# Two neighbouring steps of a graph walk share one PSUM bank, and DVE adds them when both are done

**Trace summary.** The page is one execution under the profiler, slowest core; times in us unless marked ns, Lnnn a source line. Parts: engine busy times, 40 slices in busy tenths (PEclk is TensorE's granted clock), DMA queues, the critical chain, the costliest instruction groups (busy, mean ns, idle before and its releaser), DMA issues.

```text
span 6947.5 us, 86195 instructions
## 1 busy us (share of the span) xinstructions
PE 4716.2 (68%) x22799; PEld 3488.8 (50%) x22800; DVE 3837.8 (55%) x9627; ACT 1751.8 (25%) x3490; POOL 4040.7 (58%) x3827
## 2 busy tenths in 40 slices
PE   8999489999956555554555555537898885655554
PEld 7889257777734333332333333326777773333332
DVE  6666465555536555555444444477667663554454
ACT  4555024444410000001111111115555550000000
POOL 0000466666636666664555555529989984666665
PEclk9999699999978677776767766768999997766666
DMA  6888355555633333333555555535777773333333
GB/s 244 327 353 331 123 163 202 197 196 196 203 112 100 110 111 112 109 112 124 187 186 182 188 187 183 189 130 199 247 247 251 248 240 108 98 104 102 105 104 97
DMA packets 402847, 1216.64 MB, mean 175 GB/s; under 512 B 128626, under 2 KB 204892, under 8 KB 351509
## 3 DMA queue, kind: packets, MB, share of 16 engines
q1 hardware_dynamic: 247893, 783.55, 30.8%
q0 software_dynamic: 154560, 428.42, 21.5%
HBM read 623.34 MB, written 588.32 MB: 174 GB/s over the span
## 4 chain that ended last, share of the span: by engine, by line
PE 44%; another core or an unknown queue 18%; issue 13%; DVE 10%; DVEq 5%; DMA 4%; SPq 2%; POOL 2%; ACT 0%; ACTq 0%; POOLq 0%
PE ps L1741 15%; PE ps L1765 7%; PE ps L1933 6%; PE ps L1699 5%; PE ps L1681 4%; DVEq L1024 4%; DMA ring<-rows_dram 3%; PE ps L1869 2%; DVE X L1072 2%; POOL ring_r L750 1%; DVE A L1072 1%; PE ps L1914 1%; POOL ring L746 1%; DVE S L1243 1%
## 5 line engine op out<-in xcount | busy, mean ns | idle before, releaser
L720 POOL DMA_INDIRECT ring<-table,idx x2202 | 2106.1, 956 | 1218.7 <-issue 487.7
L1741 PE MATMUL ps<-ring,W 128*128 128x256 f32 x2936 | 989.9, 460 | 493.8 <-DVE A L1072 335.1
L1741 PEld LDWEIGHTS ps<-ring,W 128*128 128x128 f32 x2936 | 601.7, 225 | 792.7 <-issue 376.2
L1741 PE MATMUL ps<-ring,A 128*128 128x256 f32 x1468 | 503.7, 489 | 357.1 <-DVE X L1072 323.2
L1072 DVE TENSOR_TENSOR X<-X,ps 128x256 f32 x1660 | 683.8, 412 | 8.4 <-PE ps L1741 5.6
L1252 DVE TENSOR_TENSOR A<-A,ps 128x528 f32<-128x528 f32 x416 | 286.8, 703 | 660.1 <-remote 513.0
L1933 PE MATMUL ps<-W_r,work_r 128*128 128x512 f32 x1960 | 618.1, 398 | 0.0
L732 POOL DMA_INDIRECT ring<-gat_table,ix x416 | 417.6, 1004 | 340.5 <-DVE ix L1267 181.1
L1059 DVE TENSOR_SCALAR W<-iota,srcf,norm 128x128 f32<-128x128 f32 x830 | 292.9, 354 | 557.4 <-remote 342.4
L1059 DVE TENSOR_SCALAR W<-iota,dloc,norm 128x128 f32<-128x128 f32 x830 | 293.5, 355 | 553.5 <-PE ps L1741 414.2
L1059 DVE TENSOR_SCALAR A<-iota,dloc,norm 128x128 f32<-128x128 f32 x830 | 293.8, 355 | 533.4 <-remote 354.0
(11 more groups left out here) (313 smaller groups left out, 9309.2 us busy)
## 6 DMA issues: line engine op xcount, KB each, us to landing
ring<-rows_dram SPq DMA_DIRECT2D x208, 528.0 KB, 5.2
table<-A SPq DMA_DIRECT2D x50, 2048.0 KB, 9.7
table<-A SPq DMA_DIRECT2D x98, 1024.0 KB
table<-X SPq DMA_DIRECT2D x48, 2048.0 KB, 10.6
table<-A SPq DMA_DIRECT2D x49, 1280.0 KB, 5.5
table<-W SPq DMA_DIRECT2D x49, 1280.0 KB, 8.3
rows_dram<-ring SPq DMA_DIRECT2D x52, 1056.0 KB
rows_dram<-A SPq DMA_DIRECT2D x52, 1056.0 KB
```

The source lines that it names most:

```text
L720: pool.indirect_dma_start(out=f_ring[:, m % NR, :], out_offset=None, in_=src, in_offset=bass.IndirectOffsetOnAxis(ap=idx[:, EDGES + m:EDGE ...
L1741: pe.matmul(ps[:, n % banks, 0:D], marks_[:, n % G, :], rows, start=True, stop=True).then_inc(wk.step_done, 1)
```

**Timings so far.**

| what | value |
|---|---|
| median of three runs | 6948.81 us (6944.09 to 6959.68) |
| profiled execution, own time | 6949.64 us |
| its span in the profile | 6947.5 us |
| PE busy over the span | 4716.2 us (68%) |
| GpSimd (POOL) busy | 4040.7 us (58%) |
| DVE busy | 3837.8 us (55%) |
| first walk, 1150 to 1985 us: PE, DVE, POOL busy | 749.8, 417.7, 494.5 us of 835 |
| second walk, 2160 to 3140 us: PE, DVE, POOL busy | 534.0, 517.5, 641.9 us of 980 |
| third walk, 5960 to 6933 us: PE, DVE, POOL busy | 525.0, 486.9, 636.5 us of 973 |

**Task.**

```python
h_all = einsum('ni,rio->nro', h, weight)             # one row per node and relation
msg = h_all[edge_src, rel_type] * norm               # gather, one row per edge
agg = segment_sum(msg, edge_dst, num_segments=n)     # sum over the edges of a node
x = layernorm(x + relu(agg))
```

**Patch.** Step n's product no longer goes to the first half of bank n % banks but to one half of a bank that it shares with its neighbour: even steps take the first 256 columns, odd steps the last 256. DVE's wait before step n's mark and addition is now for both products of the pair. PE waits for a free slot only at an even step, for both additions of the pair that had the bank before. With the same banks as before the slots are six in the first walk and eight in the others. The additions stay as they were, one per step, 128x256.

```diff
--- before.py
+++ after.py
@@ -312,6 +312,14 @@
         W_AT = {step: n for n, step in enumerate(W_STEPS)}
         W_TICK = [[W_AT[step] for step in (("pair", g), ("inner", g - EDGES)) if step in W_AT] for g in range(TILES)]
         assert len(W_STEPS) == STEPS
+
+        def slot_of(n, banks):
+
+            return ps[:, n // 2 % banks, n % 2 * D:(n % 2 + 1) * D]
+
+        def pair_done(n):
+
+            return min(n // 2 * 2 + 2, STEPS)
 
         def column(n):
             kind, m = W_STEPS[n]
@@ -1063,13 +1071,13 @@
                     window = window_of[0]
                     if n + 1 < STEPS:
                         window_of[0] = register_of(walk_win, column(n + 1), NW1 - 1)
-                    dve.wait_ge(wk.step_done, n + 1)
+                    dve.wait_ge(wk.step_done, pair_done(n))
                     if n + G < STEPS:
                         mark(n + G)
                     if n:
                         dve.wait_ge(wk.added, n)
                     a = acc_[:, bass.ds(window, 1), :].squeeze(1)
-                    dve.tensor_tensor(a, a, ps[:, n % banks, 0:D], ALU.add).then_inc(wk.added, 1)
+                    dve.tensor_tensor(a, a, slot_of(n, banks), ALU.add).then_inc(wk.added, 1)
 
                 for n in range(G):
                     mark(n)
@@ -1736,9 +1744,9 @@
                     else:
                         pe.wait_ge(got[m % NR], wk.inner_arrived(m))
                         rows = f_ring[:, m % NR, :]
-                    if n >= banks:
-                        pe.wait_ge(wk.added, n - banks + 1)
-                    pe.matmul(ps[:, n % banks, 0:D], marks_[:, n % G, :], rows, start=True, stop=True).then_inc(wk.step_done, 1)
+                    if n % 2 == 0 and n >= 2 * banks:
+                        pe.wait_ge(wk.added, n - 2 * banks + 2)
+                    pe.matmul(slot_of(n, banks), marks_[:, n % G, :], rows, start=True, stop=True).then_inc(wk.step_done, 1)
 
             def fused_products(wk):
                 def turn_row(p):
```

**Effect.** The edit hardly moved the run time (-0.33%).

| | before | after |
|---|---|---|
| median | 6951.7 us (6944.09 to 6959.91, 10 runs) | 6929.07 us (6913.47 to 6945.09, 10 runs) |
| ratio | | 0.9967, 95% interval 0.9959 to 0.9975 |
| profiled execution, own time / span | 6949.64 / 6947.5 us | 6920.43 / 6918.3 us |

The change made the kernel 22.6 us faster, 0.33%. The forecast was 2.8 us faster, and the time lies 0.9 us under the range.

A forecast was written before the change was run, and what follows sets the result against it. The prediction took gathers to bound walks two and three and PE to be mostly busy in walk one. Terms of 0 to 5 us for each later walk, 3 us for walk one and no delay gave about -3 us: 6946 us, between 6930 and 6962.

The forecast's parts named there:

- gathers set the pace there: Walks two and three: GpSimd's gathers are the limit; 968 us of the third walk's 973 us stretch is gathers and idle before them.
- four slots drain faster than they fill: Walks two and three: DVE's addition, 0.41 us, and about as much for the mark take less than a gather's 1.25 us.
- 0 to 5 us a walk: Gain given to each of walks two and three, where about 28 us of GpSimd's waits for the product could shrink.
- 58 us of PE's waits for an addition before 1150 us: Walk one's early part: six slots remove some of these 58 us, most of which is again rows arriving.
- the whole first walk 3 us: Gain given to walk one: six slots remove at most 10.7 us in 10 waits, and some of 58 us before 1150.
- the delay of the pair: An even step's addition, and DVE's mark and row work behind it, waits for the odd step; claimed off the path.
- about -3 us: The prediction's sum of its terms over all three walks, with a forecast time of 6946 us.
- way to the other side: Late DVE stalls PE some 0.3 us in 100 steps of each walk: 6975 us; slower by over 0.2% had 0.14.

**Why the prediction was wrong.**

**The main cause.** The kernel became 22.6 us faster (ratio 0.9967, 0.9959 to 0.9975), and most of it came from the first 144 steps of each of the three walks: 7.3, 6.4 and 7.2 us in the traces, 20.9 us in all. A slot is the place in PSUM that holds one step's product until DVE has added it; the change made eight of four (six of three in the first walk). In these steps PE loads eight register entries every eighth step on a kept tile, 1.92 us a time, and sends no new product meanwhile. DVE adds a sum every 0.59 us, so four slots run dry during the load and PE's restart (in the third walk 1.52 us between two additions, three slots in the first walk up to 2.50 us); with eight they don't, and with six the gap is 1.05 us at most at the loads ahead of steps 32 to 48. Step 49's product, which lets GpSimd gather on, comes some 6 us earlier (longest wait of GpSimd 33.4 us before, 27.5 us after in the third walk).

Three runs bear this out. With pairs in these steps alone the kernel took 0.24% less, with pairs everywhere else alone 0.04% less, within its interval of no change. With eight whole banks in the third walk and no pairs its first 144 steps took 159.5 us, with pairs 159.8 us, before 167.0 us: the depth makes the gain. With the loads cut to one a walk (later reused tiles then read the places of the first eight) these steps of the kernel before took 20.1 us less.

**How much of it hangs on the loads.** Not all. With the loads cut in both kernels, the pairs still saved these steps 8.6 us (487.8 to 479.3 us), so some 12 of the 20.9 us hang on the loads. A part of the rest shows in the traces: from some 10 to about 80 us after a walk's first addition the granted clock was 0.5 (1.2 GHz), and PE started the products of the steps 0.85 us apart, more slowly than DVE adds them. With the loads cut and four slots the additions of steps 24 to 28 of the second walk came 0.81, 0.85, 1.06, 0.65 and 0.71 us after the ones before them; with eight slots 0.59, 0.59, 0.91, 0.63 and 0.59 us. How the 8.6 us divide is open.

**Right: the bodies of walks two and three.** The prediction said that gathers set the pace there, at 1.25 us each, that four slots drain faster than they fill, and gave 0 to 5 us a walk. From step 144 on these walks moved by +1.7 and -0.8 us, so the time was not bound by the slots there.

**The step that failed: "four slots drain faster than they fill", taken for the whole walk.** It was worked out from one stretch, 5960 to 6933 us, in which nearly every step needs a new gather. In the first 144 steps, 508 us over the three walks (171.2 + 169.7 + 167.0), this does not hold: from about step 18 to step 48 the rows are there already, DVE and PE set the pace, and GpSimd waits for PE. The prediction had no term for these steps in walks two and three; for the first walk it named 58 us of PE's waits for an addition before 1150 us and put most of them down to rows arriving. Its term for them was in effect nothing, and they gave 20.9 us. The trace of the kernel before held the hint: of GpSimd's 472.6 us of waits for a product over all walks, these steps had 155.0 us, and the stretch that the sum used had 64.8 us.

**Too small: the rest of the first walk.** The prediction gave the whole first walk 3 us, from the 10.7 us in which PE waited for an addition. From step 144 on it took 1031.0, 1035.1, 1035.4 and 1033.4 us in four kernels without pairs there, and 1021.7, 1022.9, 1021.4 and 1026.6 us in four with pairs, some 10 us less. Over this stretch PE's waits before the steps' products fell by 30.4 us (41.9 to 11.5), of them 15.6 us by waits named after an addition (19.0 to 3.4), and 28.8 us more came before the gate's products. Whether the other waits that went also hung on a slot isn't shown. Writing the row data that the gate's products need one tick earlier cut their wait by 12 us and left the time as it was; 51.7 us of it remained, and what sets the pace there stays open.

**Right about the delay of the pair.** It was forecast to stay off the path. It is there, 2.2 to 2.9 us at step 16, when rows still arrive one by one, and is more than made up by step 48.

**Two sums of the prediction.** Its "about -3 us" is the first walk's 3 us with the other two walks at nothing; the middle of its own 0 to 5 us for each would have given 8 us less than before. Its way to the other side, 0.3 us in 100 steps of each of three walks, comes to 90 us and not to the 26 us that 6975 us stands for. That PE stalls behind a late DVE in the heads or the later bodies did not show in the times.

**Why DVE must wait for both products at all.** The Trainium skill, "PSUM — Partial Sum Buffer", under "PSUM bank collisions raise a hardware error", has two engines that use one bank at the same time as an error; no run here shows it, as no kernel here let PE write a bank of sums that DVE was reading.

**What to carry to other kernels.**

Cut a loop into its stretches before pricing a buffer: where the producer stops now and then (here for a register load) the buffer must hold what the consumer takes during that stop and the restart. Here the load began at 5874.40 us and DVE had its next product at 5877.33 us; 2.93 us at 0.59 us each are some 5 sums, an estimate, and four ran dry where eight did not. A mean over a long stretch hides a short one in which other engines set the pace, and one long wait of an engine that is the limit later (33 us of GpSimd) is the place to look. When a cause is taken out (here the loads) in both kernels, what the change still gives without it (8.6 of 20.9 us) tells how much that cause explains; taking it out of one kernel alone gave 20.1 us, which looks like the whole and isn't. Halving a bank and waiting for both halves is a cheap way to depth when rows are not scarce; and a wait that moves to another place where two engines meet isn't yet a gain.

**What the runs showed of the hardware.**

A load of eight register entries on PE took 1.92 to 1.94 us in 35 of 36 cases in the kernel before (the first took 3.02 us), and products that PE had sent before it still ran during it. A load of one entry on DVE took 0.285 us in the median of 2490 (0.280 to 1.754 us). At a granted clock of 0.5 the products of the steps started 0.85 us apart, at 1.0 they started 0.43 us apart. In the heads of the kernel before, the additions of steps 6 to 16 came mostly 5.6 us apart, though GpSimd issued their gathers 1.25 us apart, and from step 19 to step 48 of the third walk no wait of DVE is put down to a DMA any more; what spaces the early ones so stays open.

The Trainium skill, "DMA: Bandwidth & Descriptors", under "Latency and other measured facts", gives about 600 ns as the floor of a register load (`tensor_load`); DVE's 0.285 us here is below it, and the measurement decides.
